# Decoder layer: later bank waits in batch 1's scores, the cross-attention's output projection in two halves, x2's chain tile by tile, and VectorE work moved between steps

### Which function is being tuned?

```python
# 1. gated linear block, residual, layer norm
x1 = layernorm(x + attn_block(x))
# 2. cross-attention, 16 heads of 16 features
q, k, v = heads(x1 @ Wq.T + bq), heads(ctx @ Wk.T + bk), heads(ctx @ Wv.T + bv)
scores = where(mask, clip(q @ k.T / 4, -50, 50), -1e4)
probs = softmax(clip(scores, -50, 50)); probs /= probs.sum(-1) + 1e-8
delta = rs * ((probs @ v) @ Wo.T + bo)            # rs = clip(residual_scale, 0, 0.3)
delta = (delta - mean) / sqrt(var + 1e-5) * ln_gamma + ln_beta
x2 = layernorm(x1 + x1 + delta)                   # the block above adds x1 once itself
# 3. feed-forward, 704 hidden features
h = silu((x2 @ gate_w.T) * gate_s) * ((x2 @ up_w.T) * up_s)
out = layernorm(x2 + (h @ down_w.T) * down_s)
```

### What was edited?

- Scores of batch 1: the wait for the second step's bank pair now stands behind the first product of the first step, not ahead of the unit. The order of the products is unchanged.
- Weighings: the last one of batch 0 is done in batch 0's last unit (three weighings there, one in the next).
- Output projection of batch 0: one job over both token tiles, in unit 1 of batch 1, becomes two jobs of one tile each, in units 1 and 2, in the same bank; the second waits until VectorE has taken the first.
- x2's chain of batch 0 (moments, centring, sum, moments, normalising) goes tile by tile. The residual scale is multiplied into `ln_gamma` once on GpSimd, in place of a product on each inverse root.
- VectorE: the down weights' two scalings move from steps 6 and 15 of batch 0 to steps 5 and 6; the split of q's second half moves from step 4 of batch 1 to step 15 of batch 0; the turning and normalising of batch 0's last context half moves from steps 1, 2 and 3 of batch 1 to step 0.
- ScalarE: one of the two copies of down weights moves from step 5 of batch 1 to step 7.
- One of the two chunks of the last K/V projection of batch 1 stands ahead of x1's transposes.

```diff
@@ -72,7 +73,7 @@
         return {0: [(("k", 1, 0), 4)], 1: [(("a", 1), 7), (("k", 1, 1), 5)],
                 2: [(("y", 1), 7)], 3: [(("v", 1, 0), 4)], 4: [(("v", 1, 1), 5), (("x1t", 1), 6)],
                 5: [(("q", 1, 0), 4), (("v", 1, 2), 6)], 6: [(("q", 1, 1), 5)]}.get(w, [])
-    return {1: [(("delta", 0), 7)], 6: [(("x2t", 0), 2)]}.get(w, [])
+    return {1: [(("delta", 0, 0), 7)], 2: [(("delta", 0, 1), 7)], 6: [(("x2t", 0), 2)]}.get(w, [])
 
 
 def score_banks(b, s):
@@ -83,6 +84,8 @@
 
 def weighed_in(u):
 
+    if u in (UNITS - 1, UNITS):
+        return [2 * u - 1, 2 * u, 2 * u + 1] if u < UNITS else [2 * u]
     return [n for n in (2 * u - 1, 2 * u) if n >= 0]
 
...
     jobs = [
         (("zt_first", 0, 0), [0]), (("zt_first", 0, 1), [7]), (("zt_first", 1, 0), [5]),
         (("zt_first", 1, 1), [6]), (("kv", 0, 0), [2]), (("kv", 0, 1), [3]), (("aq", 0), [4]), (("k", 0, 0), [1]), (("k", 0, 1), [3]),
-        (("a", 0), [7]), (("zt", 1, 0), [5]), (("zt", 1, 1), [6]), (("y", 0), [0]), (("kv", 1, 0), [2]), (("v", 0, 0), [7]), (("v", 0, 1), [4]), (("x1t", 0), [6]), (("kv", 1, 1), [0]),
+        (("a", 0), [7]), (("zt", 1, 0), [5]), (("zt", 1, 1), [6]), (("y", 0), [0]), (("kv", 1, 0), [2]), (("v", 0, 0), [7]), (("v", 0, 1), [4]), (("kv", 1, 1), [0]), (("x1t", 0), [6]),
         (("q", 0, 0), [5]), (("aq", 1), [7]),
     ]
...
+            def scale_gain():
+                pool.wait_ge(loaded["late_row"], 16)
+                pool.wait_ge(res_ready, 2)
+                nc.gpsimd.tensor_tensor(row[:, R_LG:R_LG + D], row[:, R_LG:R_LG + D],
...
             low(gate_hl, gate_sb[:], gate_low_ready)
+            scale_gain()
             inverse_root(1)
...
                 uses[0] += 1
                 pool.wait_ge(var_ready, uses[0])
-                link(nc.gpsimd.tensor_tensor(rstd[:, b, :], var_eps[:, b, :], power[:, 0:TT], ALU.pow))
-                ins = nc.gpsimd.tensor_tensor(rstd_rs[:, b, :], rstd[:, b, :], res2[:, 0:1].to_broadcast([P, TT]),
-                                              ALU.mult)
-                ins.then_inc(rstd_ready, 1)
-            after_cross(0)
-            inverse_root(0)
+                nc.gpsimd.tensor_tensor(rstd[:, b, t:t + 1], var_eps[:, b, t:t + 1], power[:, 0:1],
+                                        ALU.pow).then_inc(rstd_ready, 1)
+            for t in range(TT):
+                for _ in ("cross", "second"):
+                    inverse_root_of(0, t)
             pool.wait_ge(down_negated, FC // DOWN_RUN)
             low(down_hl, down_sb[:], down_low_ready)
-            after_cross(1)
+            inverse_root(1)
             inverse_root(1)
             inverse_root(0)
         @block.scalar
...
                     if b == 1 and s == 5:
                         down_negative(0)
+                    if b == 1 and s == 7:
                         down_weights(1)
                     if b == 1 and s == STEPS - 1:
...
                 nc.vector.transpose(ctx_out_t[:, c, :],
...
+            def cross_moments(t):
+                dve.wait_ge(*filled("delta", 0, t))
+                link(nc.vector.bn_stats(stats[:, 0, t, :], ps[:, bank("delta", 0, t), D * t:D * (t + 1)]))
+                link(nc.vector.bn_aggr(mean_var[:, 0, t, :], stats[:, 0, t, :]))
+                nc.vector.tensor_scalar(var_eps[:, 0, t:t + 1], mean_var[:, 0, t, 1:2], res2[:, 1:2], EPS,
+                                        ALU.mult, ALU.add).then_inc(var_ready, 1)
+                roots[0] += 1
+                root_of_tile[t] = roots[0]
+            def cross_centre(t):
+                dve.wait_ge(lg_ready, 1)
+                nc.vector.scalar_tensor_tensor(out=delta[:, t, :], in0=ps[:, bank("delta", 0, t), D * t:D * (t + 1)],
+                                               scalar=mean_var[:, 0, t, 0:1], in1=row[:, R_LG:R_LG + D],
+                                               op0=ALU.subtract, op1=ALU.mult).then_inc(*take("delta", 0, t))
+            def cross_sum(t):
+                dve.wait_ge(*taken("delta", 0, t))
+                dve.wait_ge(rstd_ready, root_of_tile[t])
+                dve.wait_ge(x1b_ready[0], 16)
+                link(nc.vector.scalar_tensor_tensor(out=delta[:, t, :], in0=delta[:, t, :], scalar=rstd[:, 0, t:t + 1],
+                                                    in1=x1b[:, t], op0=ALU.mult, op1=ALU.add))
+            def second_moments(t):
+                link(nc.vector.bn_stats(stats[:, 0, t, :], delta[:, t, :]))
+                link(nc.vector.bn_aggr(mean_var[:, 0, t, :], stats[:, 0, t, :]))
+                nc.vector.tensor_scalar(var_eps[:, 0, t:t + 1], mean_var[:, 0, t, 1:2], 1.0, EPS,
+                                        ALU.mult, ALU.add).then_inc(var_ready, 1)
+                roots[0] += 1
+                root_of_tile[t] = roots[0]
+            def second_normalise(t):
+                dve.wait_ge(rstd_ready, root_of_tile[t])
+                nc.vector.tensor_scalar(x2[:, t, :], delta[:, t, :], mean_var[:, 0, t, 0:1], rstd[:, 0, t:t + 1],
+                                        ALU.subtract, ALU.mult).then_inc(x2_ready[0], 1)
             def delta_centre(b):
...
                         gate_rows(1)
                     if b == 0 and s == 5:
                         take_k_low(1, 0)
+                        scale_down(0)
                     if b == 0 and s == 6:
-                        scale_down(0)
+                        scale_down(1)
                     if b == 0 and s == 7:
                         stream1_sum(1)
                     if b == 0 and s == 8:
@@ -871,29 +899,29 @@
                         split_bo()
                         v_bias(1, 2)
                     if b == 0 and s == 15:
-                        scale_down(1)
-                    if b == 1 and s == 4:
                         split_q_high(1, 1)
                         split_q_low(1, 1)
-                    if b == 1 and s == 1:
+                    if b == 1 and s == 0:
                         turn_pv(0, 1)
-                    if b == 1 and s == 2:
                         normalise_heads(0, 1)
-                    if b == 1 and s == 3:
                         turn_heads(0, 1)
                     if b == 1 and s == 5:
-                        delta_moments(0)
+                        cross_moments(0)
+                        cross_centre(0)
                     if b == 1 and s == 6:
-                        delta_centre(0)
+                        cross_sum(0)
+                        second_moments(0)
                     if b == 1 and s == 7:
-                        stream2_sum(0)
+                        cross_moments(1)
+                        cross_centre(1)
                     if b == 1 and s == 8:
-                        stream2_stats(0, 0)
+                        cross_sum(1)
                     if b == 1 and s == 9:
-                        stream2_stats(0, 1)
-                        stream2_variance(0)
-                    if b == 1 and 10 <= s < 10 + TT:
-                        normalise(0, lambda t: delta[:, t, :], lambda t: x2[:, t, :], x2_ready[0], tiles=[s - 10])
+                        second_moments(1)
+                    if b == 1 and s == 11:
+                        second_normalise(0)
+                    if b == 1 and s == 12:
+                        second_normalise(1)
...
+            kv_proj(1, 1, [0])
             transposes(("x1t", 0), x1, x1_ready[0], 2)
-            kv_proj(1, 1)
+            kv_proj(1, 1, [1])
             pe.wait_ge(loaded["wq"], 16)
             q_proj(0, 0)
             feature_proj(("aq", 1), w_in_sb, z_t)
             def scores(b, w):
                 c, kt, _ = place(2 * w)
-                for half in range(2):
-                    begin("scores", b, 2 * w + half)
+                begin("scores", b, 2 * w)
                 if w % KT == 0:
                     pe.wait_ge(*taken("k", b, c))
                     pe.wait_ge(q_high_ready, DC * b + c + 1)
                 keys = slice(T * b + P * kt, T * b + P * (kt + 1))
-                for n, (u, v) in enumerate(((0, 0), (1, 0), (0, 1))):
-                    if w % KT == 0 and v == 1:
+                def product(n, half):
+                    u, v = SCORE_PAIRS[n]
+                    if w % KT == 0 and v == 1 and half == 0:
                         pe.wait_ge(q_low_ready, DC * b + c + 1)
-                    for r in range(4):
-                        s = 2 * w + r // 2
-                        rows = slice(32 * r, 32 * (r + 1))
-                        ins = nc.tensor.matmul(ps[:, bank("scores", b, s) + r % 2, :].rearrange("p (h s) -> p h s", h=2),
+                    s = 2 * w + half
+                    for r in range(2):
+                        rows = slice(32 * (2 * half + r), 32 * (2 * half + r + 1))
+                        ins = nc.tensor.matmul(ps[:, bank("scores", b, s) + r, :].rearrange("p (h s) -> p h s", h=2),
                                                k_hl[u][rows, c, keys], q_hl[v][rows, :, c, :], start=(n == 0),
```

(70 more changed lines are left out.)

### What does the profiler show before the change?

How to read it: one execution, slowest core, us unless ns; L and a number is a source line. 1 busy time by engine, 2 the same in 40 slices (tenths; PEclk the granted TensorE clock), 3 DMA queues, 4 the chain that set the end, 5 groups by cost and what they waited for, 6 DMA issues and landing times. The chain is left out here.

```text
span 110.7 us, 2264 instructions
## 1 busy us (share of the span) xinstructions
PE 102.3 (92%) x842; PEld 71.0 (64%) x842; DVE 87.6 (79%) x217; ACT 74.7 (67%) x112; POOL 26.1 (24%) x41
## 2 busy tenths in 40 slices
PE   6999999999999999999988998999999999999930
PEld 6846567657656665767535553533789998999820
DVE  0736995898888859889899999979979897637572
ACT  3223988968688978889879979999742352444620
POOL 7204942856252000650000003030111130200000
PEclk9999999999999999999999999999999999999997
DMA  3999999999809900089000000000077000020002
GB/s 81 280 280 334 315 418 402 302 327 232 213 7 201 178 3 6 0 157 174 6 0 0 0 6 0 0 0 6 0 145 142 6 0 0 0 95 0 6 0 95
DMA packets 8058, 12.22 MB, mean 110 GB/s; under 512 B 880, under 2 KB 5360, under 8 KB 8048
## 3 DMA queue, kind: packets, MB, share of 16 engines
q1 hardware_dynamic: 6336, 8.13, 22.4%
q0 software_dynamic: 1280, 3.80, 18.2%
q10 hardware_dynamic: 432, 0.15, 0.5%
HBM read 7.75 MB, written 0.52 MB: 75 GB/s over the span
## 5 line engine op out<-in xcount | busy, mean ns | idle before, releaser
L525 ACT ACTIVATE weights<-ps,mask_bias 128x1024 f32<-128x1024 f32 x32 | 33.9, 1112 | 6.0 <-PE ps L1155 5.4
L840 DVE TENSOR_SCALAR weights<-weights 128x1024 f32<-128x1024 f32 x32 | 21.6, 684 | 3.5 <-ACT weights L525 3.4
L1168 PE MATMUL ps<-weights,v_sb 128*32 128x256 f32 x256 | 17.8, 386 | 0.3 <-DVE weights L840 0.3
L1168 PEld LDWEIGHTS ps<-weights,v_sb 128*32 128x32 f32 x256 | 6.3, 108 | 9.8 <-DVE weights L840 3.9
L331 POOL TENSOR_TENSOR rstd<-var_eps,power 128x2 f32<-128x2 f32 x6 | 5.3, 886 | 24.1 <-DVE var_eps L603 19.5
L1155 PE MATMUL ps<-q_high,k_high 32*128 32x512 f32 x64 | 8.1, 490 | 1.5 <-ACT weights L525 0.9
L486 ACT ACTIVATE hidden_high<-silu 128x512 fp32r<-128x512 f32 x6 | 3.8, 632 | 8.3 <-DVE silu L913 6.0
L565 ACT ACTIVATE silu<-ps,col 128x256 f32<-128x256 f32 (+1 forms) x12 | 5.0, 466 | 5.8 <-PE ps L1020 5.8
L1060 PE MATMUL ps<-w_in_sb,z_t 128*128 128x512 f32 x16 | 7.9, 624 | 0.0
L1155 PEld LDWEIGHTS ps<-q_high,k_high 32*128 32x128 f32 x64 | 3.3, 181 | 7.1 <-issue 6.8
L1020 PE MATMUL ps<-x_high,gate_high 128*128 128x256 f32 x24 | 7.1, 294 | 0.2 <-issue 0.2
(11 more groups left out here) (169 smaller groups left out, 258.2 us busy)
## 6 DMA issues: line engine op xcount, KB each, us to landing
ctx_sb<-ctx_t SPq DMA_DIRECT2D x2, 512.0 KB, 7.3
w_in_sb<-w_in SPq DMA_DIRECT2D x3, 256.0 KB, 3.4
gate_sb<-gate_t SPq DMA_DIRECT2D x1, 768.0 KB, 10.7
down_sb<-down_t SPq DMA_DIRECT2D x1, 768.0 KB, 18.2
gate_low<-gate_sb POOLq DMA_DIRECT2D x1, 768.0 KB, 7.0
down_low<-down_sb POOLq DMA_DIRECT2D x1, 768.0 KB, 5.8
row<-rows SPq DMA_DIRECT2D x1, 640.0 KB, 9.3
up_sb<-up_t SPq DMA_DIRECT2D x1, 640.0 KB, 13.0
```

Of the source, the lines that this page charges most:

```text
L525: nc.scalar.activation(weights[:, (e - 1) % NE], ps[:, k0:k0 + 2, :].rearrange("p a (h s) -> p (a h) s", h=2), ACT.Exp, scale=SCORE_SCALE, ...
L840: nc.vector.tensor_scalar(w, w, E_HIGH, E_LOW, ALU.min, ALU.max).then_inc(clipped, 1)
L1168: last = nc.tensor.matmul(ps[32 * j:32 * (j + 1), bank("pv", b, c), S * half:S * (half + 1)], v_sb[:, b * KT + kt, (2 * c + half) * HG + j ...
```

### How fast was the old version?

| what | value |
|---|---|
| time, median of 3 runs | 112.42 us (112.38 to 113.03) |
| the profiled execution's own time | 112.46 us |
| its span on the core | 110.7 us |
| TensorE matmul busy | 102.3 us, 92% |
| VectorE busy | 87.6 us, 79% |
| ScalarE busy | 74.7 us, 67% |
| granted TensorE clock, mean | 0.994 |

### What was expected?

ScalarE was taken to bound batch 1's loop. -0.25 us at x1, -0.15 at the first scores and +0.3 in the loop gave about -0.1 to -0.2 us: 112.2 us, range 111.3 to 113.2 us.

### Did it help?

The edit cost 0.78% of the run time.

The changed kernel takes 113.48 us (median of 22 runs) against 112.46 us for the kernel before: ratio 1.0078, 95% interval 1.0056 to 1.0099. A second set of 12 runs gave 1.0054 (1.0027 to 1.0082). The ratios leave out runs in a slower state of the chip (four of the 22), and so the first is lower than the ratio of the two medians, 1.0091. It is slower by somewhat more than half a per cent, and 113.48 us lies outside the predicted range.

What follows compares the result with a forecast made beforehand.

Steps and rivals of the forecast that it cites:

- batch 1's loop is bound by ScalarE: Batch 1's loop: ten exps run without a gap, 11.11 us; only ScalarE's idle 0.69, 0.15 and 0.68 us can be won.
- the later bank wait: First scores of batch 1: the first score product starts some 0.15 us earlier, counted as -0.15 us.
- the wait for the late clip: Batch 1's loop: clip 1 ends near 61.7 us, so the weighing of 61.36 us waits 0.3 to 0.4 us.
- the third weighing in batch 0's last unit: End of batch 0's loop on TensorE: the forecast's sum gave it no term.
- The projection in halves: Output projection in batch 1's loop: halves hide better behind exps; second half costs 1.2 us; exps near 65.1 and 68.2 us.
- The sum over batch 1: Batch 1's part of the forecast: -0.15 us at the first scores and +0.3 us in the loop.
- The K/V chunk ahead of x1's transposes: Ahead of x1's transposes: the chunk fills TensorE's 0.28 us there, counted as -0.25 us, most of which should last.
- busy: From x1's transposes to batch 1: TensorE has no idle time, so most of the gain at x1 should last.
- Batch 0's loop: Batch 0's loop: should not move, as VectorE has room where the scalings go.
- The named way to a slower end: Batch 1: second half projection waits for VectorE to empty the bank, stalling TensorE and ScalarE over a microsecond, 113.6 us.
- The feed-forward: After batch 1's loop: the forecast's sum gave it no term.

### Why was the prediction wrong?

The prediction was 112.2 us, 111.3 to 113.2 us, with no difference beyond 1% likeliest. The kernel took 113.48 us against 112.46 us, ratio 1.0078 (1.0056 to 1.0099): within 1%, but slower where a small gain was forecast, and outside the range.

**The main cause of the outcome** is that the change does all of VectorE's turning, normalising and turning back of batch 0's last context half in one stretch of 1.86 us (58.96 to 60.82 us) after batch 1's first clip. The next clip, whose input was ready at 58.55 us, ends near 61.5 us. Two weighings on TensorE wait for it, and the projection and scores behind them come late. With these operations put back to three separate steps, and nothing else altered between the two (both have 32 unused bytes where the change deletes a tile), the ratio to the kernel before fell from 1.0049 to 0.9951 (intervals 1.0023 to 1.0075 and 0.9929 to 0.9973), and the time from batch 0's last exp pair to the feed-forward from 25.20 to 24.45 us (24.71 before the change).

**Step that failed: "batch 1's loop is bound by ScalarE", so that only its visible idle time could be won.** It was read from a timeline row in which ten exps take 11.11 us with no idle time. That row joins instructions with short gaps between them. Exps that truly follow one another start 1.01 us apart (two take 2.12 us, one 1.11 us), so ten take 10.2 us; 0.9 us was waiting. This can be worked out from the trace before the change. The Trainium skill, page "ScalarE: Activation LUTs", section "What ACT_TABLE_LOAD costs", states that back-to-back ACTIVATEs overlap by about 93 ns; the trace agrees, with 2.12 us for two of 1.11 us.

**Term mis-sized: the later bank wait.** It was given 0.15 us, at the first scores of batch 1. Alone it made the kernel before 0.5% faster (ratio 0.9950, 0.9923 to 0.9978), and the stretch from batch 0's last exp pair to the feed-forward 0.59 us shorter: TensorE no longer waited for ScalarE ahead of its scores (0.9 us in three waits before the change), and six exps took 6.20 us.

**Term mis-sized: the wait for the late clip.** The mechanism was foreseen, and so was the clip's end (forecast 61.7 us, measured near 61.5) and the wait itself (forecast 0.3 to 0.4 us, measured 0.43). But the merged work cost 0.75 us of that stretch, 0.66 us of it by the loop's last weighing. The times that follow count from batch 0's last exp pair. The weighing starts at 7.66 us before the change and at 8.06 us with the merged work, 0.40 us later, as forecast. With the turning apart it starts at 7.56 us, as TensorE comes to it earlier; and the second of the two weighings waits as well, for the clip behind, so that the two take 1.24 us in place of 1.07. What one part of a change gains must be in the schedule against which the cost of another part is read.

**Term put at nothing: the third weighing in batch 0's last unit.** The sum had no term for it. The scores of batch 1's second unit come right behind these weighings on TensorE. With the later bank wait alone there are two, ScalarE goes on with hardly a break, and its third exp of batch 1 starts 5.07 us after the start of batch 0's last pair. With three weighings and the turning apart it waits, and starts at 5.50 us; it is at 5.50 us in the changed kernel too. TensorE and ScalarE with the later bank wait alone, then with three weighings and the turning apart:

```profile
56.84 1.07 PE L1182 MATMUL ps<-weights,v_sb 128*32 128x256 f32 x16
56.73 6.24 ACT L526 ACTIVATE weights<-ps,mask_bias 128x1024 f32<-128x1024 f32 x6 [0.42 <-PE ps L1156]
```

```profile
56.37 1.50 PE L1213 MATMUL ps<-weights,v_sb 128*32 128x256 f32 x24
58.81 4.13 ACT L532 ACTIVATE weights<-ps,mask_bias 128x1024 f32<-128x1024 f32 x4 [0.43 <-PE ps L1187]
```

Three exps later the distance is the same (8.07 and 8.51 us). The two kernels also differ in VectorE's moved work, but these scores start right behind the weighings in both. No run has the third weighing alone, so what it costs at the loop's end is not shown.

**The projection in halves.** The second half was put at 1.2 us; each half took 1.37 us, 2.74 us in all against 2.36 us in one piece. The exps behind the two halves were forecast near 65.1 and 68.2 us and came at 65.08 and 68.35 us. That is luck in part: the gain of the later bank wait inside the loop and the loss by the third weighing, both missing from the forecast, pull in opposite directions. Putting the projection back in one piece while x2's chain stayed tile by tile (and one ScalarE copy went back to its old step) made it worse, ratio 1.0114 (1.0077 to 1.0151): VectorE's chain starts 0.97 us later, and TensorE waits 2.5 us in all for clips, up to 0.9 us at once, against 1.3 us and 0.4 in the changed kernel.

**The sum over batch 1**, by that same stretch: later bank wait -0.59 us, merged turning +0.75 us, all the rest (third weighing in one unit, halves, chain by tiles, q's split moved) +0.33 us, which is the difference between the runs with the turning apart and with the later bank wait alone. Together +0.49 us; the changed kernel showed +0.41 and +0.50 us in two profiles, which differ in the gap ahead of the first gate matmul (0.16 and 0.25 us), so 0.1 us is the noise of such a sum. The forecast had -0.15 and +0.3 us here. These terms hold in this order only: with the turning merged, putting back the old projection and chain left the stretch at 25.24 us.

**The K/V chunk ahead of x1's transposes** was given 0.25 us, most of which should last, as TensorE was taken to be busy from there on. Counted from the start of the first `y` projection, the first q projection starts at 7.41 us in place of 7.79: 0.38 us gained. Batch 0's last exp pair comes at 36.72 us in place of 36.81: 0.09 us is left. The step that failed is "busy". TensorE idles 0.28 us ahead of batch 0's first scores in the changed kernel, and the last product of these scores waits for VectorE's split of q in both kernels, which ends only 0.09 us earlier. TensorE's weight loads for that product, before and after:

```profile
28.10 0.19 PEld L1155 LDWEIGHTS ps<-q_low,k_high 32*128 32x128 f32 x4 [0.43 <-DVE q_low L727]
```

```profile
27.87 0.19 PEld L1184 LDWEIGHTS ps<-q_low,k_high 32*128 32x128 f32 x4 [0.30 <-DVE q_low L734]
```

**Batch 0's loop** did not suffer from the moved scalings, as predicted: from its first exp to its last pair it takes 24.99 us after the change and 25.00 before. The named way to a slower end, the second half projection waiting for its bank, did not happen: its first matmul at 65.98 us follows the weighings without idle time.

**The feed-forward** was taken as unchanged. In both profiles of the changed kernel it lasts 32.6 us, against 32.3 us before, and 32.2 us with 32 unused bytes put where the deleted tile stood. This is 0.3 us of the difference between profiles, and its cause is only partly shown (last section).

**What stays open.** From the `y` projection on, the two profiles account for +0.65 and +0.74 us (batch 1, chunk, feed-forward). That is 0.6 and 0.7%, inside the intervals of both sets of runs (1.0078 and 1.0054). Open are the share of the third weighing, that of projection and chain, and why the feed-forward is slower.

### What carries over to other kernels?

A row that joins equal instructions hides the gaps between them: divide its time by the count and compare it with the smallest start-to-start distance of the same instruction before calling the engine the bound. Place side work of an engine that others wait for in pieces between the urgent operations: here 1.9 us in one stretch, in place of three pieces, cost 1% and turned a gain of 0.5% into a loss of 0.5%. Judge each part of a combined change in the schedule that the other parts produce: here a wait of 0.4 us was forecast rightly against the old schedule, and cost 0.66 us against the new one. And follow freed time to the next wait: of 0.38 us gained ahead of batch 0's loop, 0.09 us got through.

### What did the runs show of the hardware?

The pace of the fp32r gate and up matmuls (128 x 256) differed with no instruction changed. In the kernel before they start every 0.117 us on average, in both profiles of the changed kernel every 0.120 us, in the changed kernel with 32 unused bytes every 0.117 us again, at a granted clock of 1.00 (2.4 GHz) in all. Before and after, lines of TensorE's timeline:

```profile
83.47 0.47 PE L1020 MATMUL ps<-x_high,gate_high 128*128 128x256 f32 x1
...
83.90 0.28 PE L1020 MATMUL ps<-x_high,gate_low 128*128 128x256 f32 x1
84.02 0.28 PE L1020 MATMUL ps<-x_high,gate_high 128*128 128x256 f32 x1
84.13 0.28 PE L1020 MATMUL ps<-x_low,gate_high 128*128 128x256 f32 x1
...
91.40 0.60 PE L1013 MATMUL ps<-ident,x2b 128*128 128x128 f32 x4
```

```profile
83.68 0.47 PE L1048 MATMUL ps<-x_high,gate_high 128*128 128x256 f32 x1
...
84.10 0.28 PE L1048 MATMUL ps<-x_high,gate_low 128*128 128x256 f32 x1
84.22 0.28 PE L1048 MATMUL ps<-x_high,gate_high 128*128 128x256 f32 x1
84.34 0.28 PE L1048 MATMUL ps<-x_low,gate_high 128*128 128x256 f32 x1
...
91.79 0.60 PE L1041 MATMUL ps<-ident,x2b 128*128 128x128 f32 x4
```

From the first gate matmul behind the projection to the transposes of x2 it is 8.11 and 8.10 us in the changed kernel's two profiles, and 8.02 us in the kernel before with 96 more bytes; in these three the tiles of x2's high and low part begin at a multiple of 128 bytes, as the gate weights do. In the seven other kernels, with these tiles at byte 32 or 64 of such a stretch, it is 7.93 to 7.96 us. The grouping fits an effect of the start address; but the kernel before with 96 bytes more was not slower in its time (0.9991, 0.9964 to 1.0017), so if there is one, it is worth at most 0.2 us there. No run shows its mechanism.
